# One-core vision-transformer tower: values placed by fewer transfers from a token-major copy, and the first attention steps put in another order

## What was changed

Three things are changed. The values' copy in DRAM is token-major (token, image, channel): it is stored by two transfers, one for each tile, and read into `vbd` by 6 transfers of both halves at once in place of 12. In the first rounds step 2 is interleaved with step 1: its scores come in round 0 ahead of step 1's `pv`, its softmax and exponential follow there, and in round 1 its `p_transposes` stand ahead of the output projection; there, the transposes of group 2 go between the two `c_transposes`, and the values' projection ahead of `c_transposes(s0)`. In rounds 2 to 5 `c_transposes(s0)` and `c_out(s0)` stand ahead of the second norm's transposes (`turn_second`) and their copy (`high_2`). The load of group 4's pixels moves from ScalarE's queue to SyncE's, behind the placing of group 1's values.

```diff
             def place_v(g):
...
-                sp.dma_start(v_dram[g].rearrange("(t p) e -> p t e", p=P), v_tok).then_inc(v_stored, 16)
+                by_token = v_dram[g].rearrange("(t b) e -> t b e", t=NP)
+                for t in range(TILES):
+                    sp.dma_start(by_token[:, t * SB:(t + 1) * SB].rearrange("t b e -> b t e"), v_tok[:, t]
+                                 ).then_inc(v_stored, 16)
...
-                    for hf in range(2):
-                        at = hf * EH + h * DK
-                        sp.dma_start(vbd[h * NT:h * NT + NP, g % 2, :, hf, h * DK:(h + 1) * DK],
-                                     v_dram[g].rearrange("(b t) e -> t b e", t=NP)[:, :, at:at + DK]
-                                     ).then_inc(v_in[g % 2], 16)
+                    cols = slice(h * DK, (h + 1) * DK)
+                    sp.dma_start(vbd[h * NT:h * NT + NP, g % 2, :, :, cols].rearrange("p b f d -> p (b f) d"),
+                                 halves[:, :, cols]).then_inc(v_in[g % 2], 16)
...
                 if i + 1 < G:
                     place_v(i + 1)
+                if i == 0:
+                    load_x(4)
...
         TensorE, the loop
-                scores(s0)
+                if i != 1:
+                    scores(s0)
...
                     pv(s0)
                     p_transposes(s1)
+                    scores(s1 + 1)
                     pv(s1)
                     continue
                 if i == 1:
                     c_transposes(0)
-                    c_transposes(1)
                 if prj:
                     turn_group(p)
+                if i == 1:
+                    c_transposes(1)
+                    p_transposes(s0)
...
-                p_transposes(s0)
+                if i >= 2:
+                    p_transposes(s0)
...
-                if emb and i >= 2:
-                    turn_second(d)
+                if i == 1:
+                    project_group(p, 2)
                 c_transposes(s0)
-                if not emb:
+                if i >= 2:
                     turn_second(d)
...
         ScalarE, the loop
                     c_out(s0)
+                    exp(s1 + 1)
                     c_out(s1)
...
-                if not emb or i == 1:
-                    c_out(s0)
+                c_out(s0)
                 high_2(d)
                 if emb and i >= 2:
-                    c_out(s0)
                     qk_out(p, 1)
...
         VectorE, the loop
                     summed = softmax_sum(s1)
+                    softmax_top(s1 + 1)
                     context(s1, summed)
+                    summed = softmax_sum(s1 + 1)
                     continue
-                softmax_top(s0)
+                if i >= 2:
+                    softmax_top(s0)
...
-                if i == 1:
-                    summed = softmax_sum(s0)
```

More of the change, by code:

```diff
@@ L252, in place_v @@
                 sp.wait_ge(dve_val, g + 1)
-                sp.dma_start(v_dram[g].rearrange("(t p) e -> p t e", p=P), v_tok).then_inc(v_stored, 16)
+                by_token = v_dram[g].rearrange("(t b) e -> t b e", t=NP)
+                for t in range(TILES):
+                    sp.dma_start(by_token[:, t * SB:(t + 1) * SB].rearrange("t b e -> b t e"), v_tok[:, t]
+                                 ).then_inc(v_stored, 16)
                 if g >= 2:
                     sp.wait_ge(pe_pv, STEPS * (g - 1))
-                sp.wait_ge(v_stored, 16 * (g + 1))
+                sp.wait_ge(v_stored, 16 * TILES * (g + 1))
+                halves = by_token.rearrange("t b (f e) -> t (b f) e", f=2)
                 for h in range(HH):
-                    for hf in range(2):
-                        at = hf * EH + h * DK
-                        sp.dma_start(vbd[h * NT:h * NT + NP, g % 2, :, hf, h * DK:(h + 1) * DK],
-                                     v_dram[g].rearrange("(b t) e -> t b e", t=NP)[:, :, at:at + DK]
-                                     ).then_inc(v_in[g % 2], 16)
+                    cols = slice(h * DK, (h + 1) * DK)
+                    sp.dma_start(vbd[h * NT:h * NT + NP, g % 2, :, :, cols].rearrange("p b f d -> p (b f) d"),
+                                 halves[:, :, cols]).then_inc(v_in[g % 2], 16)
             sp.wait_ge(pe_fold, 4)
@@ L393, in p_transposes @@
                 if s >= 2:
-                    pe.wait_ge(act_ct, s)
+                    pe.wait_ge(act_ct, 1 if s == 2 else s)
                 for tl in range(2):
@@ L404, in pv @@
                 if s % STEPS == 0:
-                    pe.wait_ge(v_in[g % 2], 16 * 2 * HH * (g // 2 + 1))
+                    pe.wait_ge(v_in[g % 2], 16 * HH * (g // 2 + 1))
                 if s == 0:
@@ L593, in _ @@
                 if i == 1:
-                    project_group(p, 2)
                     turn_second(d)
@@ L814, in _ @@
             qk_out(0, 0)
-            load_x(4)
             for i in range(G):
@@ L831, in _ @@
                     high_1(p)
-                exp(s0)
+                if i >= 2:
+                    exp(s0)
                 if a >= XS and emb:
@@ L950, in values @@
                 if g >= 1:
-                    dve.wait_ge(v_stored, 16 * g)
+                    dve.wait_ge(v_stored, 16 * TILES * g)
                 dve.tensor_tensor(v_tok, qkv_bank(g, 2)[:, 0:TILES * E].rearrange("p (t e) -> p t e", e=E),
```

## What the kernel has to compute

```python
h = patch_embed(x)                                # 128 images x 16 patches x 192; weight folded by pinv
h = concatenate([cls, h], axis=1)                 # 17 tokens per image
h = h + attention(layernorm(h))                   # 12 heads of 16; output projection
h = h + ffn(layernorm(h))                         # 192 -> 768, exact gelu, -> 192
```

```python
qkv = x @ w_qkv + b_qkv                           # split in q, k, v, by 12 heads
attn = softmax(einsum('bhsd,bhtd->bhst', q, k) / sqrt(16))
ctx = einsum('bhst,bhtd->bhsd', attn, v)
return ctx @ w_out + b_out
```

## Where the time went without the edit

| What | Value |
|---|---|
| median of three runs | 214.05 us |
| the profiled execution: its own time, its span | 215.85 us, 214.0 us |
| busy TensorE matmul / VectorE / ScalarE / GpSimd | 201.6 / 134.2 / 103.5 / 30.1 us |
| the chain that ended last, by engine | PE 82%, DVE 9%, ACT 3%, issue 3%, DMA 2% |
| transfers from v_dram to vbd | 96 of 16.0 KB, 2.1 us (median) from issue to landing |
| the same issues on SyncE's queue (line 260) | 303 ns least, 448 ns median, 1659 ns most |
| issues of the six class-token transfers (line 275, 4.0 KB each) | 547 to 602 ns |
| span of 50 to 66 us | TensorE busy 13.12 of 16.00 us, granted clock 0.89 |
| span of 87.95 to 109.44 us (one round) | TensorE busy 21.36 of 21.49 us, granted clock 1.00 |

### Profiler output for the unedited kernel

The page is one execution under the profiler, slowest core; times in us unless marked ns, Lnnn a source line. Parts: engine busy times, 40 slices in busy tenths (PEclk is TensorE's granted clock), DMA queues, the critical chain, the costliest instruction groups (busy, mean ns, idle before and its releaser), DMA issues.

```text
span 214.0 us, 6040 instructions
## 1 busy us (share of the span) xinstructions
PE 201.6 (94%) x2453; PEld 183.0 (85%) x2453; DVE 134.2 (63%) x390; ACT 103.5 (48%) x246; POOL 30.1 (14%) x36
## 2 busy tenths in 40 slices
PE   6999899996879999999999999999999898999995
PEld 3777899984668999899989998999899787879894
DVE  1002776985599788948894879487946656575201
ACT  0202042562338942894289418951893486253330
POOL 9100258020013001300130013001300000111000
PEclk9999999998899999999999999999999999999999
DMA  6999781633521362341230123011301121010101
GB/s 181 349 365 273 243 265 42 184 38 57 80 96 40 31 172 67 33 150 37 47 33 0 38 49 30 5 37 44 33 3 37 40 28 12 3 41 0 38 0 55
DMA packets 35963, 17.53 MB, mean 82 GB/s; under 512 B 28256, under 2 KB 33248, under 8 KB 35936
## 3 DMA queue, kind: packets, MB, share of 16 engines
q1 hardware_dynamic: 34464, 14.77, 27.3%
q10 hardware_dynamic: 1472, 2.38, 3.5%
HBM read 13.88 MB, written 3.27 MB: 80 GB/s over the span
## 4 chain that ended last, share of the span: by engine, by line
PE 82%; DVE 9%; ACT 3%; issue 3%; DMA 2%; POOL 0%; SPq 0%; DVEq 0%; ACTq 0%
PE d L296 35%; PE mid L296 26%; PE a_ps L296 8%; PE v L296 4%; PE a_ps L420 3%; PE a_ps L397 3%; PE v L347 2%; DMA pinv_s<-pinvt 2%; PE v L348 1%; DVE st L884 1%; DVE wt_s L926 1%; ACT qZ L695 1%; ACT pT L679 1%; DVE xT L902 1%; DVE ssum L916 1%
## 5 line engine op out<-in xcount | busy, mean ns | idle before, releaser
L1153 POOL TENSOR_TENSOR rstd<-ve,mhalf 128x2 f32<-128x2 f32 (+1 forms) x18 | 12.4, 690 | 165.1 <-DVE ve L888 165.1
L296 PE MATMUL d<-xT,win_s 128*128 128x256 f32 (+1 forms) x210 | 28.1, 287 | 1.1 <-DVE xT L902 0.7
L296 PEld LDWEIGHTS d<-xT,win_s 128*128 128x128 f32 x210 | 25.8, 188 | 2.7 <-DVE xT L902 1.2
L672 ACT ACTIVATE pexp<-ssub 128x272 f32<-128x272 f32 x16 | 6.9, 429 | 34.0 <-DVE ssub L910 34.0
L756 ACT ACTIVATE gl<-d,bin_s 128x256 f32<-128x256 f32 (+1 forms) x42 | 16.8, 484 | 6.2 <-PE d L296 6.1
L296 PE MATMUL d<-w_s,gl 128*128 128x192 f32 x108 | 19.3, 327 | 0.0
L296 PEld LDWEIGHTS d<-w_s,gl 128*128 128x128 f32 x108 | 17.7, 190 | 0.1
L907 DVE TENSOR_REDUCE smax<-mid 128x24 f32<-128x408 f32 x16 | 9.2, 577 | 13.6 <-PE mid L296 13.6
L679 ACT ACTIVATE pT<-a_ps 102x512 f32<-102x512 f32 x15 | 8.9, 597 | 14.6 <-PE a_ps L397 14.6
L296 PE MATMUL a_ps<-vbd,pT 102*32 102x96 f32 x480 | 13.0, 249 | 2.5 <-issue 1.2
L296 PE MATMUL mid<-w_s,gl 128*128 128x192 f32 x84 | 14.9, 327 | 0.0
(11 more groups left out here) (136 smaller groups left out, 433.5 us busy)
## 6 DMA issues: line engine op xcount, KB each, us to landing
x_s<-xt SPq DMA_DIRECT2D x6, 768.0 KB, 6.2
wt_s<-wt SPq DMA_DIRECT2D x8, 288.0 KB, 4.4
x_s<-xt ACTq DMA_DIRECT2D x2, 768.0 KB, 5.9
v_dram<-wt_s SPq DMA_DIRECT2D x8, 192.0 KB, 2.0
vbd<-v_dram SPq DMA_DIRECT2D x96, 16.0 KB, 2.1
out_p<-wt_s SPq DMA_DIRECT2D x8, 192.0 KB, 1.9
pinv_s<-pinvt SPq DMA_DIRECT2D x8, 128.0 KB, 5.2
w_s<-w ACTq DMA_DIRECT2D x1, 576.0 KB, 4.0
```

What stands on the lines that cost most here:

```text
L296: return pe.matmul(out, lhsT, rhs, start=start, stop=stop)
L672: act.activation(pexp[:].rearrange("p t (c k) -> p c t k", c=HSETS)[:, 0:2], ssub[:, 1:5, :].rearrange("p (c t) k -> p c t k", c=2), ACT.E ...
L1153: pool.tensor_tensor(rstd[:, ln, at:at + n], ve[:, ln, at:at + n], mhalf[:, 0:n], ALU.pow).then_inc(pool_rstd, 1)
```

## A guess before measuring

TensorE, busy 21.36 of 21.49 us in steady rounds, was taken as the bound. Hand-over savings of 3.6 us plus 1.2 us in rounds 2 to 5 made 4.8 us off; forecast 209.4 us, range 207.6 to 211.6.

## Measured

Run time went down by 1.5%.

The change is faster: 211.64 us median of four runs (211.39 to 212.08) against 214.42 us of four runs of the kernel before (213.91 to 215.43; the three that the first median came from and one more), a ratio of 0.9847 with a 95% interval of 0.9812 to 0.9882. The profiled execution took 211.82 us by its own time, with a span of 210.0 us; that of before took 215.85 and 214.0 us. So the two traces lie 4.0 us apart, the medians 2.8 us. Where runs are counted further down, those more than 1.5% above the fastest of their kernel are left out, as they are from the ratios; the medians beside the ratios are of all runs.

A forecast was written before the change was run, and what follows sets the result against it.

The forecast's parts named there:

- Values come in time: Hand-over from round 0 to 1: six issues at half the time land the values early; 1.2 us wait gone.
- The slow stretch of the clock: Behind that wait at the hand-over: most of TensorE's stretch at granted clock 0.50 goes too, about 1 us.
- Step 2 filling the waits: Hand-over: step 2's scores and group 2's transposes fill TensorE's later waits, some returning before step 3's softmax; 1.4 us kept.
- Contexts ahead of the second norm: Rounds 2 to 5: the earlier context copy spares the probabilities' transposes 0.3 us a round, 1.2 us in all.
- The strongest way to the other side: Hand-over: larger transfers issue twice as slowly, second store delays them, first product about 1 us later, clock still falls; 215 us.

## Review

### Why the prediction was right in its direction and its causes, and too large in its sum

The main cause of the outcome: TensorE, nearly gapless from the second round on, was made to wait less in three places, and those microseconds reach the end. Take three stretches that follow on each other: from the projection that starts at about 44 us to the first product with the values, from there to the product of step 3 (the second step of group 1), and the four rounds from there to the product of step 11. In one trace before and one after, both at the full clock throughout, they take 107.54 us before (6.17 + 15.49 + 85.88) and 104.07 us after (4.63 + 14.74 + 84.70), so 3.5 us less. The largest part, 1.5 us of it (6.17 less 4.63), is the first product with the values, which no longer waits for its transfers: with the placing of the values changed alone, that stretch took 4.59 us and the kernel 213.43 us, against 214.84 us for the runs of the kernel before at the full clock.

The forecast took 4.8 us off the median of 214.05 us, in four terms: 1.2 us for the wait, 1 us for a slow stretch of the clock, 1.4 us for step 2 (the first step of group 1) filling further waits, 1.2 us for the steady rounds. By those two traces they are worth 1.5, nothing, 0.75 and 1.2 us. The forecast was 209.4 us, range 207.6 to 211.6; the measured 211.64 us lies at the upper end, against a median of before that a fourth run had raised to 214.42 us; the measured ratio, 0.9847, applied to 214.05 gives 210.8 us. In a second measurement the gain was 4.1 us (211.59 against 215.71 us); three of the seven runs of before had a lowered clock there, and against the other four it was 3.3 us, close to the 3.5 of the traces.

- **Values come in time: right.** The prediction read the 1.20 us wait without a named releaser as a wait for the twelve transfers. With the placing alone that wait was zero. The size of the margin was wrong: six issues were counted at half the time of twelve, 3.4 us off, less 0.4 us for a second store. But the larger transfers took 0.67 us each to issue in the change (3.99/6) where the smaller took 0.57, and the two stores took 1.34 us where one had taken 0.39, so the second cost 0.95 us. From the store's start to the last issue's end the time went from 9.57 us to 7.54 us with the placing alone and 7.67 us in the change: 2.0 and 1.9 us, not 3.0. This just covers the wait; in one trace 0.26 us of it was left, where the queue was busy with the class tokens' transfers until 39.5 us and began the store 1.3 us later than in the other trace of the change. The Trainium skill, in "DMA: Bandwidth & Descriptors", section "Anatomy of one DMA", gives a fixed cost of about 2.0 us per transfer, on another issuing path; the landings here, 2.1 us for 16 KB and 2.4 us for 32 KB, agree in that doubling the bytes hardly lengthens one.

- **The slow stretch of the clock, counted at 1 us: the first step that failed.** The prediction counted on a fall to half the clock behind the wait, seen in one execution, and took its price off the median of others. That execution had taken 215.85 us, 1.8 us above the median of 214.05 us from which the sum was subtracted. A second trace of the same program had a longer wait, 1.49 us, and kept the clock at 1.00. Of the four traces with a late first product (1.13 to 1.74 us), two fell to the lower level of 1.2 GHz and two did not; of 27 runs of the kernel before whose clock is on record from one chip, 21 kept the full clock. In the unchanged kernel the fall cost 1.36 us where it came and nothing where it did not, so a full 1 us was too much for the likeliest run. The mechanism holds all the same: none of the 22 runs of kernels with the quicker placing had a lowered clock, and 20 of 60 without it had. The Trainium skill's page "TensorE: Matmul & The Clock Gate", Part 1, calls the warm-up at a kernel's start run-variable for one and the same kernel. In the middle of this kernel the fall varies in the same way: of two traces of the unchanged program one has it and one has not.

- **Step 2 filling the waits, counted at 1.4 us: the second step that failed.** The prediction said that some would return as a wait for step 3's softmax and kept 1.4 us. The waits behind the first product did shrink, from 0.69, 0.75 and 1.16 us to 0, 0.31 and 0.20, but 1.12 us came back ahead of step 3's transposes of the probabilities, and the stretch from the first product to step 3's got only 0.76 us shorter (15.50 us with the placing alone, 14.74 us with the change). The returned wait comes mainly from VectorE's program order: it idled 0.81 us for GpSimd's root in the second norm before it came to step 2's context and step 3's softmax. With these two put ahead of the normalisation, the wait vanished, the stretch fell to 13.43 us and the kernel took 210.32 us against 211.59. And with the new order alone, without the quicker placing, nothing was gained that could be measured (214.97 against 215.19 us), because the first product was as late as ever and step 2's product ran into its own late values.

- **Contexts ahead of the second norm: right.** 0.3 us in each of four rounds, 1.2 us, was forecast; the four rounds went from 85.95 to 84.64 us, and with this part alone to 84.69. By its runs at the full clock this part alone took 214.02 us against 214.84.

The strongest way to the other side, larger transfers issuing twice as slowly, did not come: one issue of the first group grew by 0.1 us.

What stays open is why the clock fell in one late execution and not in the next; the length of the wait does not decide it. Nor is it known in how many of the first four runs of the kernel before it fell, since their clocks are not on record.

### What to carry to other kernels

Before a sum is taken off a median, compare the profiled execution's own time with that median, and count a stretch of lowered clock only as often as it occurs: the mean granted clock of every run tells. Two medians of one program differed by 0.5% here because the clock fell in different shares of their runs; at the full clock they agreed to 0.01 us (3 and 21 runs). When one engine's work is pulled forward, follow the other engines' program order to the next consumer: a filled gap came back as a wait of nearly the same size, and moving two steps of VectorE's work ahead of an idle wait for another engine won it back. Fewer and larger transfers shorten a queue's issue time by less than their number says, so measure the margin from the store to the last landing.

### What the runs showed of the hardware

In the first placing SyncE's queue took 0.57 us to issue a 16 KB transfer of 256 short runs and 0.67 us for a 32 KB one of 512; over the whole kernel the medians are 0.45 and 0.63 us, and the class tokens' 4 KB transfers took 0.55 to 0.60 us. So the time goes with the number of transfers more than with their size. After an idle stretch of 1.1 to 1.7 us the granted clock fell to about 0.50 in two of four traces, and not at once: before the change the product at 49.56 us still took 0.87 us, that at 51.69 us took 1.51. The 31 runs of the kernel before ranged from 214.06 to 218.7 us; the 21 at the full clock took 214.06 to 215.79 us. The traces show that what precedes the first stretch, up to the projection at 44 us, alone moves by over a microsecond.
